# A graph network's edge gathers: 192 rows of every sixteenth group fetched one by one instead of 128, and none before the third turn

### What does this kernel compute?

```python
# layer 0: attention
h = (x @ W).reshape(N, 4, 24)
e = leaky_relu(a_src[src] + a_dst[dst], 0.2)
e = exp(e - segment_max(e, dst)[dst])
out = segment_sum((e / segment_sum(e, dst)[dst])[:, :, None] * h[src], dst)
x = layernorm(x + layernorm_affine(x + out @ proj_W.T + proj_b))
# layer 1: keys and values by source, queries by destination, edge features
score = exp(clip((K[src] * Q[dst] / sqrt(12) * E).sum(-1), -5, 5))
x = layernorm(x + segment_sum(V[src] * score, dst) / (segment_sum(score, dst) + 1e-6))
```

### What was edited?

In every sixteenth group 64 more rows are fetched singly: lanes 64 to 127 of the third tile. GpSimd gathers the first two tiles in full and 64 lanes of the third. ScalarE issues 96 single rows (slots 1 to 4, 6 to 9 and 11 to 14, eight in each) and SyncE 96 (11, 11 and 10 in slots 5 to 7, then eight in each slot to 15), out of 32 registers instead of 25; SyncE fills its registers four times a pair instead of three. In the first pair of turns of phase 0 nothing is fetched singly, and GpSimd gathers all four tiles of group 15. ScalarE loads the list of phase 0 after the rows of `x` are kept, no longer before them, and in four DMAs instead of two; phase 1's list too takes four.

```diff
+EXTRA = 64
+SINGLE = P + EXTRA
+BY_ACT = shares(0, [(0, {1: 8, 2: 8, 3: 8, 4: 8}), (5, {6: 8, 7: 8, 8: 8, 9: 8}), (10, {11: 8, 12: 8, 13: 8, 14: 8})])
+BY_SP = shares(96, [(5, {5: 11, 6: 11, 7: 10}), (8, {8: 8, 9: 8, 10: 8}), (11, {11: 8, 12: 8, 13: 8}), (14, {14: 8, 15: 8})])
+FETCHES = 32
+LISTS = 32 * (1 + (EXTRA > 0))
+ROWS = 16 * SINGLE
...
 # first phase, ScalarE
         act.dma_start(d.REL.rearrange("(k t) e -> t k e", k=2), rel_16[:, :, :]).then_inc(s.rel_stored, 16)
-        load_fetched(act, z, d, s.idx_row[0], s.idx_row_in)
...
 # fetch_rows
-        eng.reg_load(regs[0:b - a], idx_row[0:1, bass.ds(m * P + a, b - a)])
+        at = m * P + a if a < P else m * EXTRA + (idx_row.shape[1] // SINGLE * P + a - P)
+        eng.reg_load(regs[0:b - a], idx_row[0:1, bass.ds(at, b - a)])
...
-            eng.dma_start(place[lane:lane + 1, QUAD - 1, :], table[bass.ds(at, 1), :]).then_inc(rows_in, 16)
+            j, part = (QUAD - 1, lane) if lane < P else (QUAD - 2, lane - EXTRA)
+            eng.dma_start(place[part:part + 1, j, :], table[bass.ds(at, 1), :]).then_inc(rows_in, 16)
...
 # load_fetched
+    for at, lane, n, j in ((0, 0, P, QUAD - 1), (z.NPAIR * P, P - EXTRA, EXTRA, QUAD - 2)):
+        eng.dma_start(idx_row[0:1, at:at + last * n].rearrange("o (m p) -> o m p", p=n), groups[:, :, lane:, j],
+                      allow_slow_non_contiguous=True).then_inc(idx_row_in, 16)
+        eng.dma_start(idx_row[0:1, at + last * n:at + last * n + n], final[:, lane:, j],
+                      allow_slow_non_contiguous=True).then_inc(idx_row_in, 16)
...
 # edge phase 0, GpSimd
-                by_rows = g % FETCH == FETCH - 1
-                to = s.place[0] if by_rows else got[:, g % RING, :, :]
+                to = s.place[0] if g % FETCH == FETCH - 1 else got[:, g % RING, :, :]
+                by_rows = g % FETCH == FETCH - 1 and g > FETCH
                 for j in range(QUAD - by_rows):
-                    pool.indirect_dma_start(to[:, j, :], None, d.T0,
-                                            bass.IndirectOffsetOnAxis(ap=s.idx[:, g, j:j + 1], axis=0)
+                    n = P - EXTRA if by_rows and j == QUAD - 2 else P
+                    pool.indirect_dma_start(to[0:n, j, :], None, d.T0,
+                                            bass.IndirectOffsetOnAxis(ap=s.idx[0:n, g, j:j + 1], axis=0)
...
 # edge phase 0, SyncE (ScalarE's slot returns in the same way)
+            if isinstance(it, int) and it < 2:
+                if i == FETCH - 1:
+                    sp.wait_ge(s.idx_row_in, LISTS)
+                    sp.wait_ge(s.t0_stored, 16 * s.t0_parts)
+                return
             if i == 5:
-                if isinstance(it, int) and it == 0:
-                    sp.wait_ge(s.idx_row_in, 32)
-                    sp.wait_ge(s.t0_stored, 16 * s.t0_parts)
-                    sp.wait_ge(s.x_kept, RING)
                 sp.wait_ge(msg_done, p * z.G + m * FETCH + RING)
...
 # edge phase 0, ScalarE, ahead of its slots
+        act.wait_ge(s.x_kept, RING)
+        load_fetched(act, z, d, s.idx_row[0], s.idx_row_in)
...
 # edge phase 1, GpSimd
                 for j in range(QUAD - by_rows):
-                    pool.indirect_dma_start(to[:, j, :], None, d.T1,
-                                            bass.IndirectOffsetOnAxis(ap=s.idx[:, g, j:j + 1], axis=0)
+                    n = P - EXTRA if by_rows and j == QUAD - 2 else P
+                    pool.indirect_dma_start(to[0:n, j, :], None, d.T1,
+                                            bass.IndirectOffsetOnAxis(ap=s.idx[0:n, g, j:j + 1], axis=0)
```

More of the change, by code:

```diff
@@ L44 @@
 FETCH = 2 * RING
-ROWS = 16 * P
 TWO = 16 * (2 * QUAD - 1)
@@ L58, in shares @@
     return loads, rows
-BY_ACT = shares(0, [(1, {2: 6, 3: 6, 4: 6, 5: 6}), (6, {7: 7, 8: 6, 9: 6, 10: 6}), (11, {12: 7, 13: 6, 14: 6})])
-BY_SP = shares(68, [(5, {5: 6, 6: 5, 7: 6, 8: 5}), (9, {9: 6, 10: 5, 11: 6, 12: 5}), (13, {13: 6, 14: 5, 15: 5})])
-FETCHES = 25
+EXTRA = 64
[5 more added lines that the diff above has]
+ROWS = 16 * SINGLE
 def sizes(n_nodes, n_edges):
@@ L680, in fetch_rows @@
             at = eng.snap(regs[lane - base], min_val=0, max_val=table.shape[0] - 1)
-            eng.dma_start(place[lane:lane + 1, QUAD - 1, :], table[bass.ds(at, 1), :]).then_inc(rows_in, 16)
+            j, part = (QUAD - 1, lane) if lane < P else (QUAD - 2, lane - EXTRA)
+            eng.dma_start(place[part:part + 1, j, :], table[bass.ds(at, 1), :]).then_inc(rows_in, 16)
 def load_fetched(eng, z, d, idx_row, idx_row_in):
[L687 to L693, removed]
+    head, last = (z.NPAIR - 1) * FETCH * GE, z.NPAIR - 1
+    groups = d.src[0:head].rearrange("(o m g p j) -> o m g p j", o=1, g=FETCH, p=P, j=QUAD)[:, :, FETCH - 1, :, :]
+    final = d.src[z.E - GE:z.E].rearrange("(o p j) -> o p j", o=1, j=QUAD)
+    for at, lane, n, j in ((0, 0, P, QUAD - 1), (z.NPAIR * P, P - EXTRA, EXTRA, QUAD - 2)):
[3 more added lines that the diff above has]
+                      allow_slow_non_contiguous=True).then_inc(idx_row_in, 16)
 def turn_of(it):
@@ L871, in slot @@
             i = RING * odd + k
+            if isinstance(it, int) and it < 2:
+                if i == FETCH - 1:
+                    act.wait_ge(s.idx_row_in, LISTS)
+                return
             if i == 1:
-                if isinstance(it, int) and it == 0:
-                    act.wait_ge(s.idx_row_in, 32)
-                    act.wait_ge(s.t0_stored, 16 * s.t0_parts)
                 act.wait_ge(msg_done, p * z.G + m * FETCH + RING)
@@ L913, in passed @@
             held(act, nobody)
+        act.wait_ge(s.t0_stored, 16 * s.t0_parts)
         act.sem_inc(s.kv_stored, STORED)
@@ L1043, in slot @@
                 elif k == RING - 1:
-                    dve.wait_ge(gathered[k], p * (z.NPAIR * TWO - 64) + m * TWO + 64 + 48 * odd)
-                    if by_rows:
-                        dve.wait_ge(s.rows_in[0], p * (z.NPAIR * ROWS) + m * ROWS + ROWS)
+                    first = isinstance(it, int) and it == 1
+                    dve.wait_ge(gathered[k], p * (z.NPAIR * TWO - 48) + m * TWO + (128 if first else 80 + 48 * odd))
+                    if by_rows and not first:
+                        dve.wait_ge(s.rows_in[0], p * ((z.NPAIR - 1) * ROWS) + m * ROWS)
                 else:
@@ L1253, in slot @@
                 if isinstance(it, int) and it == 0:
-                    sp.wait_ge(s.idx_row_in, 64)
+                    sp.wait_ge(s.idx_row_in, 2 * LISTS)
                     sp.wait_ge(s.kv_stored, p_all * (z.NW * STORED) + STORED)
@@ L1278, in slot @@
             i = RING * odd + k
+            if i == 0 and isinstance(it, int) and it == 0:
+                act.wait_ge(s.idx_row_in, 2 * LISTS)
             if i == 1:
-                if isinstance(it, int) and it == 0:
-                    act.wait_ge(s.idx_row_in, 64)
                 act.wait_ge(msg_done, p * z.G + m * FETCH + RING)
@@ L1484, in build @@
         raw_end = RING * QUAD * D
-        s.acc = [sb("acc0", [P, max(z.NPAD, QUAD * 2 * D + z.NPAIR * P)]), sb("acc1", [P, max(z.NPAD, raw_end + RING * QUAD * ACC0, QUAD * ROW0 + z.NPAIR * P)])]
-        assert QUAD * ROW0 + z.NPAIR * P <= raw_end
+        s.acc = [sb("acc0", [P, max(z.NPAD, QUAD * 2 * D + z.NPAIR * SINGLE)]), sb("acc1", [P, max(z.NPAD, raw_end + RING * QUAD * ACC0, QUAD * ROW0 + z.NPAIR * SINGLE)])]
+        assert QUAD * ROW0 + z.NPAIR * SINGLE <= raw_end
         s.raw_x = s.acc[1][:, 0:raw_end].rearrange("p (g j c) -> p g j c", g=RING, j=QUAD)
@@ L1494, in build @@
             s.place.append(room[:, 0:QUAD * cols].rearrange("p (j c) -> p j c", j=QUAD))
-        s.idx_row = [s.room_e[0:1, 0:z.NPAIR * P],
-                     s.acc[0][0:1, QUAD * cols:QUAD * cols + z.NPAIR * P].bitcast(I32)]
+        s.idx_row = [s.acc[1][0:1, QUAD * ROW0:QUAD * ROW0 + z.NPAIR * SINGLE].bitcast(I32),
+                     s.acc[0][0:1, QUAD * 2 * D:QUAD * 2 * D + z.NPAIR * SINGLE].bitcast(I32)]
         s.w_kvq = sb("w_kvq", [D + 1, 3 * D])
```

### What does the profiler show before the change?

The page is one execution under the profiler, slowest core; times in us unless marked ns, Lnnn a source line. Parts: engine busy times, 40 slices in busy tenths (PEclk is TensorE's granted clock), DMA queues, the critical chain, the costliest instruction groups (busy, mean ns, idle before and its releaser), DMA issues. The chain is left out here.

```text
span 2102.2 us, 47405 instructions
## 1 busy us (share of the span) xinstructions
PE 1457.0 (69%) x8315; PEld 1357.1 (65%) x8315; DVE 1408.0 (67%) x4403; ACT 526.7 (25%) x1453; POOL 1551.3 (74%) x1643
## 2 busy tenths in 40 slices
PE   6444444444444444444469988998998998988997
PEld 6444444444444444444468988988988987988986
DVE  5566666666676576576566776776776776776776
ACT  3222322322223223223211222222222222222222
POOL 7677777777777777777567777777777777777775
PEclk8555555555555555555555555555555555555555
DMA  8343333343333433433266555555555555555553
GB/s 168 73 82 82 78 82 77 77 83 77 83 78 75 86 74 75 86 75 75 62 134 158 151 151 159 151 150 159 151 151 159 151 150 159 150 151 160 150 156 95
DMA packets 243348, 244.08 MB, mean 116 GB/s; under 512 B 109047, under 2 KB 216263, under 8 KB 243015
## 3 DMA queue, kind: packets, MB, share of 16 engines
q0 software_dynamic: 65520, 124.09, 25.9%
q1 hardware_dynamic: 157250, 104.15, 19.6%
q10 hardware_dynamic: 20245, 12.96, 2.3%
HBM read 227.05 MB, written 13.96 MB: 115 GB/s over the span
## 5 line engine op out<-in xcount | busy, mean ns | idle before, releaser
L1226 POOL DMA_INDIRECT room_t<-T,idx x780 | 738.0, 946 | 261.0 <-issue 234.2
L815 POOL DMA_INDIRECT got<-T,idx x748 | 706.7, 945 | 236.8 <-issue 220.9
L949 PE MATMUL bank<-hot,msg 128*100 128x40 f32 x1664 | 323.0, 370 | 489.7 <-DVE msg L1081 489.7
L949 PEld LDWEIGHTS bank<-hot,msg 128*100 128x100 f32 x1664 | 293.1, 282 | 505.2 <-DVE msg L1081 505.2
L1333 PE MATMUL bank<-w_e,attr_t 97*128 97x96 f32 x1664 | 413.8, 430 | 8.9 <-DVE got L1385 7.2
L1333 PEld LDWEIGHTS bank<-w_e,attr_t 97*128 97x128 f32 x1664 | 376.4, 331 | 19.7 <-issue 19.1
L1343 PE MATMUL bank<-hot,msg 128*104 128x40 f32 x1664 | 320.9, 368 | 38.4 <-DVE msg L1417 36.1
L1343 PEld LDWEIGHTS bank<-hot,msg 128*104 128x104 f32 x1664 | 309.4, 291 | 57.1 <-DVE msg L1417 56.0
L1319 PE MATMUL bank<-cst,room_e 128*96 128x128 f32 x832 | 222.0, 422 | 9.0 <-DMA room_e<-in_edge_attr_dram 4.8
L1381 DVE TENSOR_TENSOR got<-room_t,bank 128x384 f32<-128x384 f32 x195 | 107.1, 549 | 142.7 <-DMA room_t<-T,idx 108.0
L1270 ACT ACTIVATE bank<-sc_c 128x32 f32<-128x32 f32 x208 | 41.8, 201 | 612.6 <-DVE sc_c L1392 579.0
(11 more groups left out here) (170 smaller groups left out, 1744.0 us busy)
## 6 DMA issues: line engine op xcount, KB each, us to landing
dst_b<-REL SPq DMA_DIRECT2D x416, 120.0 KB
room_e<-in_edge_attr_dram SPq DMA_DIRECT2D x208, 192.0 KB
acc<-T ACTq DMA_DIRECT2D x884, 0.4 KB
acc<-T ACTq DMA_DIRECT2D x884, 0.8 KB
acc<-T SPq DMA_DIRECT2D x780, 0.4 KB
room_t<-T,idx POOLq DMA_INDIRECT x780
acc<-T SPq DMA_DIRECT2D x780, 0.8 KB
got<-T,idx POOLq DMA_INDIRECT x748
```

The costliest lines, as they stand in the source:

```text
L815: pool.indirect_dma_start(to[:, j, :], None, d.T0, bass.IndirectOffsetOnAxis(ap=s.idx[:, g, j:j + 1], axis=0)).then_inc(gathered[g % RING] ...
L949: ins = pe.matmul(ps_acc[0:ACC0, 0:WIN], msg[:, n % PAR, j, :], hot[:, n % HOTS, j, :], start=(j == 0), stop=(j == QUAD - 1))
L1226: pool.indirect_dma_start(to[:, j, :], None, d.T1, bass.IndirectOffsetOnAxis(ap=s.idx[:, g, j:j + 1], axis=0)).then_inc(gathered[g % RING] ...
```

### What were the times without the change?

| | |
|---|---|
| median of 3 runs | 2108.22 us |
| profiled execution | 2104.09 us, span 2102.2 us |
| granted TensorE clock, mean | 0.51 of full |
| GpSimd busy | 1551.3 us, 74% |
| TensorE busy | 1457.0 us, 69% |
| VectorE busy | 1408.0 us, 67% |
| ScalarE busy | 526.7 us, 25% |
| phase 0: first gather of T0 to last | 47 to 1038 us |
| phase 1: first gather of T1 to last | 1062 to 2086 us |

### Faster or slower?

Run time went up by 5.2%.

The changed kernel takes 2219.74 us (median of 4 runs, 2215.57 to 2223.47) beside 2109.64 us for the kernel before (4 runs). The ratio is 1.0519, with a 95% interval of 1.0498 to 1.054: 5.2% slower.

What follows compares the result with a forecast made beforehand. GpSimd's gathers were taken to bound both edge phases. Added gather 1.25, smaller gathers -8.8, start -7.5, later list +1 and phase ends +4 summed to about -10 us, thus 2098 us, range 2088 to 2107 us.

Steps and rivals of the forecast that it cites:

- the ring of eight groups: Both phases: some 40 us of GpSimd's work should hide added row issues, about 14 us a pair on SyncE, 10 on ScalarE.
- The prediction's rival: Phase 1: SyncE falls behind VectorE, about 3 us for each of 13 pairs, smaller gather saves nothing; 2140 us; slower 0.07.
- The smaller gather: GpSimd, both phases: 25 gathers cut from 128 to 64 rows, each saving 0.35 us of a possible 0.47 us, -8.8 us.
- The added gather: Group 15 of phase 0, first pair: four gathers on GpSimd, one more than before, +1.25 us.
- The start: Phase 0, second turn: without first-pair single rows delaying the window load, GpSimd's 8.2 us stand nearly all comes back, -7.5 us.
- the later list: Start of phase 0: ScalarE's later list load may delay the first exponential, +1 us.
- Phase ends: End of each phase: the last group already waits 2.76 us for single rows; 2 us more a phase, +4 us.

Runs made afterwards that it cites:

- the four other kernels with the same start: Changed kernel with, in phase 1: 128 single rows again, 2100.2 us; 36 SyncE rows left out, 2101.83 us; 36 ScalarE rows out, 2202.89 us; 18 SyncE rows out, 2151.37 us.

### Why was the prediction wrong?

The forecast was 2098 us, 10 us faster than before. It measured 2219.74 us, 110 us slower.

**The step that failed: that the ring of eight groups hides the added issue time inside a phase.** The prediction said that 36 more rows make about 14 us a pair on SyncE, that GpSimd may run eight groups (some 40 us) ahead, and that the cost would show only at the end of each phase, 2 us each. (A pair of turns is 16 groups; phase 1 has 13 pairs. A single row is one that SyncE or ScalarE fetches with a DMA of its own.) The 14 us came out, with some luck: the stretch of a pair in which SyncE issues single rows went from 50.2 to 64.1 us. A row cost 0.42 to 0.43 us and not 0.39 us, so that 36 are 15.4 us, and the fourth fill of the registers, which the sum left out, added about 1.6 us; against that stood one fill of 4.9 us in the old stretch that took at most 1.6 us in the new one. But a ring hides a delay that comes once and is made up later; it does not hide one that comes back in every pair. The ring lasted for the first pairs only: GpSimd's steps from pair to pair in phase 1 were 79.0, 79.0 and 86.1 us at first and 86.2 to 89.3 us from there on. SyncE issues in order, and between the rows stand the loads of windows, destinations and edge features for each of the eleven groups. Those eleven groups now reach VectorE at one per 5.8 us instead of GpSimd's 4.9 to 5.0 us. The five groups without rows could have made up for it, but there SyncE waits for VectorE, which waits for the last edge features and rows, 24.4 us in one chain. The pair is therefore the sum of 64.0 and 24.4 us, 88.4 us, against 78.6 us before, when GpSimd set the pace, and twelve pairs times 9.8 us are 118 us. With 18 rows fewer on SyncE the sum was 56.4 + 25.8 = 82.2 us and the kernel took 2151 us; with 36 fewer the stretch was 48.6 us, GpSimd set the pace again and it took 2102 us.

**The main cause, outright:** the time that SyncE takes to issue 36 added single rows in every pair of phase 1. Putting phase 1 back to 128 rows gives 2100.2 us; leaving out 36 rows of SyncE's in phase 1 gives 2101.8 us; leaving out 36 of ScalarE's there only 2202.9 us; and the kernel before with its unchanged 128 rows split 32 to 96, so that SyncE has the 96, takes 2200.3 us. The Trainium skill's page "Perfetto Trace Analysis", section "What 'DMA-bound' means", names this case: bound on "the DMA sequencer", whose track is "solid DMA slices". The trace agrees: between 1523 and 1587 us the chain that ended last stays on SyncE, which waits for no other engine; its gaps are its own address and register work and a few of at most 0.35 us.

**The strongest way to a slower time was named, and mis-sized.** The prediction's rival was SyncE falling behind VectorE in phase 1, at "about 3 us for each of 13 pairs", 2140 us, with a chance of 0.07 for any slower time. The mechanism is the one that happened, and the smaller gather saved almost nothing, as the rival had it; the term was 9.8 us. The trace of before would have allowed its size: six rows issued in 2.32 us have five steps between them, (2.32 - 0.23) / 5 = 0.42 us a row and not 0.39 us, and 60 rows, the sets of three loads between them and the register loads already filled 50 us of the 55 us that GpSimd takes for the eleven groups. 36 x 0.42 = 15 us more cannot fit. How much the pair grows needed the chain behind the stretch as well.

**The smaller gather.** Taken as -0.35 us each for 25 of them, -8.8 us. It measured 0.91 us against 0.95 us, -1 us in all. The prediction had said that nothing showed how much of the cost follows the row count; from 128 to 64 rows nearly nothing does. The Trainium skill's page "DMA: Bandwidth & Descriptors", section "Anatomy of one DMA — SWDGE (gpsimd) path", says of descriptor generation: "You can emit a lot of descriptors before the incremental cost shows up". By that the saving would be near nothing, and the trace agrees, with 0.04 us less for 64 rows fewer.

**The added gather** of phase 0: +1.25 us, as said.

**The start.** Nearly all of an 8.2 us stand of GpSimd was to come back, -7.5 us, with +1 us for the later list. In the changed kernel the stand was still 6.8 us; in the four other kernels with the same start 3.9, 5.5, 4.9 and 1.2 us, one profile each. With the later list included, the stand shrank by 1.4 to 7.0 us. That SyncE's rows lengthen it is borne out: with 96 of them in that pair instead of 60 it was 12.8 us. But ScalarE's first exponential came at 66.3 us instead of 63.3 us, 3 us and not 1 us later, and between 66 and 78 us the DMA engines were 0.94 busy against 0.32 before, at 94 GB/s. In the four others they were 0.79, 0.81, 0.76 and 0.61 busy there, and the least busy has the shortest stand. That these are the list's single indices is argued, not shown.

**Phase ends.** +2 us each was expected. From the last gather of phase 0 to the first of phase 1 it took 24.4 us before and 24.4 us after; with phase 1 put back to 128 rows 24.2 us. So the end of phase 0 cost nothing. The end of phase 1 cannot be told apart from the lag of the pairs in the changed kernel; with phase 1 put back it took 16.8 us from the last gather, against 17.0 us before.

**Phase 0** has 96 rows on SyncE too and lost nothing: there SyncE issues two loads a group and not three, its stretch is 58.4 us, and from the start of one to the start of the next it is 77.9 us ((973.2 - 116.0) / 11), within the 78.9 us a pair that GpSimd takes there. How much room remains was not measured.

### What carries over to other kernels?

When work is moved to an engine that is "25% busy", or that shows no busy time at all, as SyncE here, add up its in-order queue over the stretch in which the work must be done, issue by issue, against the pace of the engine that sets the time; a single-row DMA costs 0.42 us of the queue here. Ask what stands behind the new issues in the same queue, and who needs it. A ring of buffers covers a delay that comes once; a delay in every turn uses the ring up, here within three pairs, and then adds up, above all where the rest of the turn hangs in one chain behind it.

### What did the runs show of the hardware?

- A gather of 128 rows took 0.945 to 0.949 us on GpSimd and one of 64 rows 0.91 us, with 0.30 us to the next in both cases. Between these two sizes the price is for the gather, not for its rows.
- A single-row DMA with its address from a register costs SyncE's queue 0.42 to 0.43 us (15.4 us for 36, 7.6 us for 18), though the issue itself stands as 0.23 us in the trace.
- Filling 16 to 32 registers from SBUF took SyncE 1.13 to 2.47 us, and ScalarE about 2.15 us, in the changed kernel. In phase 1 of the kernel before, the first fill of a pair (22 registers) took SyncE about 1.8 us and the second, of as many, 4.8 to 5.06 us in pair after pair; why is open.
- The step back to the head of the loop over pairs took SyncE 2.58 us and VectorE 2.86 us in the chain. In a serial chain these are paid in every pair.
- With phase 1 put back to 128 rows the kernel was 0.3% faster than before (interval 0.9947 to 0.9996). In its profile the first gather of T1 starts 3.4 us earlier (1058.5 instead of 1061.9 us), and from there to the end of the span it is 0.7 us less (1039.6 instead of 1040.3 us). The 3.4 us fit the stand of GpSimd at the start, 3.9 instead of 8.2 us, less the added gather of 1.25 us.
